# x loaded sooner at an image's stage boundaries, x1 kept in the image's place, ScalarE's row pass written contiguously

### What does this kernel compute?

```python
# layer 0
x = x + conv_block(gn(x))      # silu(conv1x1), depthwise 1x1/3x3/5x5, pointwise, silu, + y, silu,
                               # channel attention, 7x7 spatial attention, group norm, silu
# layer 1
y      = gn(x)
hidden = einsum(y, w_hidden)                 # 64 -> 304 channels
q, k, v, v_value = split(depthwise3x3(hidden), 4)
# 8x8 patches: rfft2 of q, k, v; three outputs of amplitudes and phases; irfft2; LayerNorm over channels
x = x + einsum(concat(v_value * out1, v_value * out2, v_value * out3), w_proj)
```

### What does the change do?

Four things.

- At the joint of two images, SyncE loads the first two chunks of the next image's x as soon as the last row pass has read `xraw` (`yp_done`), ahead of the last output stores. `image_done` is given when those stores have been issued; SyncE itself still waits for them to land before it goes on.
- In the residual stage, only x chunks 0 to 3 go to `xring`; chunk j from 4 on is loaded into the place of chunk j-4 in `img`, added there and stored from there. A chunk's load is issued when the chunk whose place it takes has been added (`added`), before that chunk's store.
- At the end of that stage, patch row 0 is loaded once chunks 0 to 11 are stored, ahead of the stores of chunks 12 to 15, without its top row, which VectorE writes into `xraw` from the mean; the top pad row of `x1d` is no longer stored. VectorE waits for all x1 stores before it writes that row and gives `layer1_ready`.
- `normalise_rows` writes `ynorm` contiguously and reads `xraw` in steps of a row; before, it read contiguously and wrote in steps of 8 elements.

The choice of a loop's first place (`head_slot`) stands in both kernels alike.

```diff
             with sp.Fori(0, B) as b:
-                sp.wait_ge(image_done, b + 1)
...
-                for k in range(2):
-                    load_x(k, k)
...
-                def load_again(j, k):
+                def chunk_at(j, q, ring):
+                    half = slice(64 * q, 64 * q + 64)
+                    return pairs(xring[half, (j + 1) % 4, :]) if ring else img[half, bass.ds(j * 8 - 32, 8), :]
+
+                def load_again(j, k, ring=False):
 
                     for q in range(2):
-                        sp.dma_start(pairs(xring[64 * q:64 * q + 64, k, :]),
-                                     xv[q, :, bass.ds(j * 8, 8), :]).then_inc(xr_sems[k], 16)
-
-                def store_x1(j, k):
+                        sp.dma_start(chunk_at(j, q, ring), xv[q, :, bass.ds(j * 8, 8), :]).then_inc(xr_sems[k], 16)
+
+                def added(j):
+
                     for par in range(2):
                         sp.wait_ge(x1_done[par], b * (UNITS // 2) + j * 2 + 2)
...
-                with sp.Fori(0, N_CHUNKS // 4 - 1) as i:
+                for j in range(4):
+                    added(j)
+                    load_again(4 + j, (j + 1) % 4)
+                    store_x1(j, (j + 1) % 4, ring=True)
+                with sp.Fori(1, N_CHUNKS // 4 - 1) as i:
                     for j in range(4):
-                        k = (j + 1) % 4
-                        store_x1(i * 4 + j, k)
-
-                        sp.wait_ge(st3_done, b * UNITS + i * 16 + (4 * j + 4))
-                        sp.wait_ge(x1_stored[k], b * 128 + i * 32 + 32)
-                        load_again(i * 4 + (j + 4), k)
-                for j in range(4):
-                    store_x1(N_CHUNKS - 4 + j, (j + 1) % 4)
-                sp.wait_ge(pad_done, b + 1)
-
-                for k in range(4):
-                    sp.wait_ge(x1_stored[k], b * 128 + 128)
-                for r in (H + 1, 0):
...
+                        added(i * 4 + j)
+                        load_again(i * 4 + (j + 4), (j + 1) % 4)
+                        store_x1(i * 4 + j, (j + 1) % 4)
...
+                for k in range(4):
+                    sp.wait_ge(x1_stored[k], b * 128 + 96)
                 load_rows(0)
+                for j in range(4):
+                    added(N_CHUNKS - 4 + j)
+                    store_x1(N_CHUNKS - 4 + j, (j + 1) % 4)
                 for k in range(2):
                     load_residual(k, k)
+                for k in range(4):
+                    sp.wait_ge(x1_stored[k], b * 128 + 128)
+                sp.wait_ge(pad_done, b + 1)
+                sp.dma_start(x1d[bass.ds(b, 1), :, H + 1:H + 2, :].rearrange("o c r w -> (o c) (r w)"),
+                             padrow[:, :]).then_inc(pad_stored, 16)
+                sp.wait_ge(pad_stored, b * 16 + 16)
+                sp.wait_ge(ln_ready, b + 1)
                 load_next(following, 0)
...
+                sp.wait_ge(yp_done, b * PROWS + PROWS)
+                for k in range(2):
+                    load_x(following, k, k)
                 for k in range(2):
                     store_rows(PROWS - 2 + k, k)
+                sp.sem_inc(image_done, 1)
                 for k in range(2):
                     sp.wait_ge(st_sems[k], b * 512 + 512)
-
-                sp.sem_inc(image_done, 1)
+                sp.sem_inc(image_stored, 1)
...
-                    i = fn(ynorm[p0:p1, k, a, w0:w0 + W, :].rearrange("p w r -> p r w"), xraw[p0:p1, a],
+                    i = fn(ynorm[p0:p1, k, a, w0:w0 + W, :], xraw[p0:p1, a].rearrange("p r w -> p w r"),
                            ACT.Identity, bias=shift[p0:p1], scale=cols[p0:p1, 23:24])
...
-                bodies(dve, residual0, N0, 1, 16, peel=16)
+                bodies(dve, residual0, N0, 1, 16, peel=32)
...
+                for k in range(4):
+                    dve.wait_ge(x1_stored[k], b * 128 + 128)
+                v.tensor_copy(xraw[0:64, 0, 0, :], mean[0:64].to_broadcast([64, W]))
```

More of the change, by code:

```diff
@@ L195, in build @@
         image_done = sem("image_done")
+        image_stored = sem("image_stored")
         x_in_sems = [sem(f"x_loaded{k}") for k in range(2)]
@@ L380, in _, with load_x @@
                 load_next(slice(0, 1), j)
+            def load_x(image, j, k):
+                xi = x_in[image].rearrange("o c (i q) w -> (o q) c i w", q=2)
+                for q in range(2):
+                    sp.dma_start(img[64 * q:64 * q + 64, bass.ds(j * 8, 8), :],
+                                 xi[q, :, bass.ds(j * 8, 8), :]).then_inc(x_in_sems[k], 16)
+            for k in range(2):
+                load_x(slice(0, 1), k, k)
             with sp.Fori(0, B) as b:
-                sp.wait_ge(image_done, b + 1)
                 xv = x_in[bass.ds(b, 1)].rearrange("o c (i q) w -> (o q) c i w", q=2)
[L385 to L388, removed]
-                for k in range(2):
-                    load_x(k, k)
                 with sp.Fori(1, N_CHUNKS // 2) as i:
@@ L395, in _ @@
                         sp.wait_ge(y_done, b * UNITS + i * 8 + (4 * k - 7))
-                        load_x(i * 2 + k, k)
+                        load_x(bass.ds(b, 1), i * 2 + k, k)
                 sp.wait_ge(red_done, b * UNITS + UNITS)
@@ L410, in store_x1 @@
-                def store_x1(j, k):
+                        sp.dma_start(chunk_at(j, q, ring), xv[q, :, bass.ds(j * 8, 8), :]).then_inc(xr_sems[k], 16)
+                def added(j):
                     for par in range(2):
                         sp.wait_ge(x1_done[par], b * (UNITS // 2) + j * 2 + 2)
+                def store_x1(j, k, ring=False):
                     for q in range(2):
                         sp.dma_start(x1v[q, :, bass.ds(j * 8, 8), :],
-                                     pairs(xring[64 * q:64 * q + 64, k, :])).then_inc(x1_stored[k], 16)
+                                     chunk_at(j, q, ring)).then_inc(x1_stored[k], 16)
@@ L418, in _ @@
                 sp.wait_ge(sac_done, b + 1)
                 for j in range(3):
-                    load_again(j, j + 1)
+                    load_again(j, j + 1, ring=True)
                 for par in range(2):
                     sp.wait_ge(out2_done[par], b * (UNITS // 2) + UNITS // 2)
-                load_again(3, 0)
-                with sp.Fori(0, N_CHUNKS // 4 - 1) as i:
-                    for j in range(4):
-                        k = (j + 1) % 4
-                        store_x1(i * 4 + j, k)
-                        sp.wait_ge(st3_done, b * UNITS + i * 16 + (4 * j + 4))
-                        sp.wait_ge(x1_stored[k], b * 128 + i * 32 + 32)
-                        load_again(i * 4 + (j + 4), k)
@@ L442, in _ @@
-                sp.wait_ge(ln_ready, b + 1)
+                load_again(3, 0, ring=True)
+                for j in range(4):
[3 more added lines that the diff above has]
+                with sp.Fori(1, N_CHUNKS // 4 - 1) as i:
+                    for j in range(4):
+                        added(i * 4 + j)
+                        load_again(i * 4 + (j + 4), (j + 1) % 4)
+                        store_x1(i * 4 + j, (j + 1) % 4)
@@ L447, in load_rows @@
                     for half, a, dy in ((0, 0, 0), (1, 0, 1), (0, 1, 2), (1, 1, 2)):
-                        sp.dma_start(xraw[64 * half:64 * half + 64, a],
-                                     sv[:, bass.ds(j * 8 + dy, 8), :]).then_inc(xp_done, 16)
+                        top = 1 if isinstance(j, int) and j == 0 and dy == 0 else 0
+                        sp.dma_start(xraw[64 * half:64 * half + 64, a, top:P],
+                                     sv[:, bass.ds(j * 8 + (dy + top), P - top), :]).then_inc(xp_done, 16)
                 def store_rows(j, k):
@@ L977, in residual0 @@
                         pool.wait_ge(gs_done, b * UNITS + m + 1)
-                        xs = xring[:, (t // 4 + 1) % 4, 512 * (t % 4):512 * (t % 4) + 512]
-                        tt(xs, xs, gring[:, s % 4, :], ALU.add).then_inc(x1_done[1], 1)
+                        xs = (pairs(xring[:, (t // 4 + 1) % 4, 512 * (t % 4):512 * (t % 4) + 512])
+                              if s < 16 else unit(m - 16))
+                        tt(xs, xs, pairs(gring[:, s % 4, :]), ALU.add).then_inc(x1_done[1], 1)
                 bodies(pool, residual0, N0, 0, 16, peel=16)
@@ L1200, in _, with x_unit @@
                 small(v.tensor_tensor(cols[:, 34:35], gn_b, cols[:, 33:34], ALU.subtract))
-                def x_unit(s):
-                    t = s % 16
-                    return xring[:, (t // 4 + 1) % 4, 512 * (t % 4):512 * (t % 4) + 512]
+                def x_unit(m, s):
+                    return (pairs(xring[:, (s // 4 + 1) % 4, 512 * (s % 4):512 * (s % 4) + 512])
+                            if s < 16 else unit(m - 16))
                 def residual0(m, s, g):
@@ L1212, in residual0 @@
                         dve.wait_ge(gs_done, b * UNITS + m + 1)
[L1213 removed]
+                        v.tensor_tensor(x_unit(m, s), x_unit(m, s), pairs(gring[:, s % 4, :]),
```

(3 more changed lines are left out.)

3 lines of the change are left out of this document (removed).

### Where does the old version spend its time?

How to read it: one execution, slowest core, us unless ns; L and a number is a source line. 1 busy time by engine, 2 the same in 40 slices (tenths; PEclk the granted TensorE clock), 3 DMA queues, 4 the chain that set the end, 5 groups by cost and what they waited for, 6 DMA issues and landing times.

```text
span 28631.2 us, 398486 instructions
## 1 busy us (share of the span) xinstructions
PE 25972.5 (91%) x108858; PEld 15841.0 (55%) x108858; DVE 24261.6 (85%) x45752; ACT 19333.8 (68%) x32088; POOL 1432.6 (5%) x1028
## 2 busy tenths in 40 slices
PE   6699996999969999699996999969999699996999
PEld 2466644666446664466644666446664466644666
DVE  6699986999869998699986999869998699986998
ACT  4577765777657776577765777557775577766776
POOL 0100001000010001100011000110001100011000
PEclk9899998999989999899998999989999899998999
DMA  2222212222122221322113221132211321113221
GB/s 49 68 47 46 47 31 71 47 45 47 27 71 47 45 47 27 75 46 48 43 26 77 45 47 43 27 75 46 47 43 27 80 47 45 39 26 80 47 45 40
DMA packets 1186123, 1378.47 MB, mean 48 GB/s; under 512 B 52266, under 2 KB 1118870, under 8 KB 1118998
## 3 DMA queue, kind: packets, MB, share of 16 engines
q1 hardware_dynamic: 1185687, 1373.67, 20.8%
HBM read 1102.53 MB, written 270.86 MB: 48 GB/s over the span
## 4 chain that ended last, share of the span: by engine, by line
issue 84%; PE 8%; DMA 3%; POOL 2%; ACT 2%; SPq 1%; ACTq 0%; DVE 0%; POOLq 0%; DVEq 0%
DMA x_scratch<-arena 2%; PE psum L660 2%; POOL arena L959 2%; PE psum L681 1%; PE psum L632 1%; ACT arena L840 1%; PE psum L610 1%; PE psum L707 1%; PE psum L661 1%; PE psum L633 1%; SPq L407 0%; PE psum L665 0%; ACT arena L807 0%; ACT arena L906 0%; SPq L414 0%
## 5 line engine op out<-in xcount | busy, mean ns | idle before, releaser
L660 PE MATMUL psum<-WA,arena 128*128 128x304 f32 x24576 | 7091.5, 425 | 269.4 <-ACT arena L840 238.3
L660 PEld LDWEIGHTS psum<-WA,arena 128*128 128x128 f32 x24576 | 4595.3, 190 | 2190.2 <-issue 670.6
L889 ACT ACTIVATE arena<-arena 128x304 f32<-128x304 f32 x3072 | 1403.3, 457 | 2897.3 <-DVE arena L1321 2897.3
L840 ACT ACTIVATE arena<-arena,cols 64x2048 f32<-64x2048 f32 (+1 forms) x768 | 3196.6, 4164 | 134.8 <-DMA arena<-x_scratch 128.1
L1147 DVE SCALAR_TENSOR_TENSOR arena<-arena,tap_w 128x512 f32<-128x512 f32 x4096 | 3094.7, 756 | 145.4
L850 ACT ACTIVATE arena<-psum 128x304 f32<-128x304 f32 x4096 | 1529.7, 425 | 2030.2 <-PE psum L665 2024.1
L661 PE MATMUL psum<-WB,arena 128*128 128x304 f32 x8192 | 2770.7, 420 | 0.0
L1239 DVE SCALAR_TENSOR_TENSOR arena<-arena 80x1216 f32<-80x1216 f32 (+1 forms) x2048 | 2164.9, 1096 | 246.6 <-ACT arena L857 245.6
L681 PE MATMUL psum<-arena,FR 128*80 128x304 f32 x6144 | 2136.6, 430 | 186.6 <-ACT arena L850 166.3
L1286 DVE TENSOR_TENSOR arena<-psum,param 80x304 f32<-80x304 f32 x2048 | 961.8, 471 | 1542.9 <-PE psum L681 1499.5
L681 PE MATMUL psum<-arena,FI 128*80 128x304 f32 x6144 | 2153.3, 432 | 114.6 <-ACT arena L906 108.7
(11 more groups left out here) (163 smaller groups left out, 43396.0 us busy)
## 6 DMA issues: line engine op xcount, KB each, us to landing
arena<-x_scratch SPq DMA_DIRECT2D x1024, 512.0 KB, 7.4
arena<-in_x SPq DMA_DIRECT2D x800, 512.0 KB, 6.2
x_scratch<-arena SPq DMA_DIRECT2D x256, 512.0 KB, 6.8
arena<-x_scratch SPq DMA_DIRECT2D x512, 256.0 KB, 3.9
out<-arena SPq DMA_DIRECT2D x512, 256.0 KB, 3.3
arena<-band_scratch SPq DMA_DIRECT2D x8, 1344.0 KB, 5.7
band_scratch<-arena SPq DMA_DIRECT2D x1, 1344.0 KB, 4.8
x_scratch<-padrow SPq DMA_DIRECT2D x16, 64.0 KB, 2.0
```

Of the source, the lines that this page charges most:

```text
L660: mm(o, pixels(q, slice(0, 128), 0, dx), WA[:, dx, :], start=(dx == 0), stop=False)
L840: i = fn(ynorm[p0:p1, k, a, w0:w0 + W, :].rearrange("p w r -> p r w"), xraw[p0:p1, a], ACT.Identity, bias=shift[p0:p1], scale=cols[p0:p1, ...
```

### How fast was the old version?

| what | us |
|---|---|
| median of three runs | 28,628.43 |
| lowest and highest run | 28,617.42 and 28,642.73 |
| the profiled execution | 28,632.99 |
| its span, first to last instruction | 28,631.2 |
| TensorE busy over the span | 25,972.5 (91%) |
| VectorE busy | 24,261.6 (85%) |
| ScalarE busy | 19,333.8 (68%) |
| GpSimd busy | 1,432.6 (5%) |

### What did the forecast say?

TensorE was taken to bound layer 1, waits for transfers the residual stage, and the joints to cost their whole length. 281 + 516 + 25 + 65 = 887 us off 28,633 gave 27,746, range 27,490 to 28,290.

### Did it help?

The edit saved 1.6% of the run time.

| | before | after |
|---|---|---|
| median of 4 runs, us | 28,628.47 (28,617.42 to 28,642.73) | 28,175.54 (28,167.14 to 28,189.27) |
| ratio, 95% interval | | 0.9842 [0.9825, 0.9859] |
| profiled execution, us (span) | 28,633.0 (28,631.2) | 28,189.27 (28,187.5) |

The change gains 453 us, 1.6%. The forecast was 27,746, a gain of 887: the time is inside the range, but it lies next to the rival in which the row pass gains nothing (28,287), 430 us from the forecast.

What follows compares the result with a forecast made beforehand.

Steps and rivals of the forecast that it cites:

- the rival in which the row pass gains nothing: ScalarE's row pass: stepped reading costs as much as stepped writing, pass stays at 4.16 us; 28,287 us, chance 0.20.
- residual stage and its end: Residual stage up to the row pass: loads no longer wait for stores, row pass begins 35.2 us sooner per image; 281 us.
- row passes in layer 1: ScalarE in layer 1: a pass under 3.27 us stops lengthening TensorE's steps, 2.08 us a row, 31 rows, 8 images; 516 us.
- first-row passes: Patch row 0, before any matmul: three passes in series, each 1.06 us shorter, 8 images; 25 us, between 0 and 51.
- joint: Between two images: no wait for landed output stores or for x, 9.3 us at each of 7 places; 65 us.
- the middle, 3.1 us: ScalarE's row pass: price taken for the stepped read, between 2.03 and 4.16 us.
- upper end of 4.16: ScalarE's row pass: same price as before the change, 4.16 us, if a step costs the same on either side.
- the lower bound: ScalarE's row pass: price when contiguous on both sides, 2.03 us, from 0.862 ns an element.
- Any pass under 3.27 us removes that whole: Layer 1: a pass fitting ScalarE's 3.27 us of idleness removes the 2.08 us a row that passes cost TensorE.
- all at 209: Residual stage: loads and stores all run at 209 GB/s, stage as long as before; 28,027 us, chance 0.12.
- all at 379: Residual stage: all transfers run at 379 GB/s once the queue never empties; 27,498 us, chance 0.15.
- the rival on the other side: ScalarE's row pass becomes dearer, outweighing the transfers' 346 us from 4.61 us on; 29,900 us at 6.3 us, chance 0.10.

Runs made afterwards that it cites:

- flat pass: The changed kernel with the row pass reading and writing contiguously, leaving out the rearrangement inside a patch row: 27,634.45 us, 0.9655.
- old pass: The changed kernel with the row pass as before the change (contiguous read, stepped write), all else as changed: 28,242.32 us, 0.9868.
- four slices: The changed kernel with a patch row's stepped passes cut so each of its four steps carries a quarter, from the second row on: 27,749.89 us, 0.9694.
- kernel with late stores: The changed kernel with the stores of chunks 0 to 11 issued only after the residual stage's last load: 28,225.5 us, 0.9856.

### Why was the prediction half right?

Its terms, against what the traces of before and after show (means over the images, times their number):

| term | forecast, us | measured, us |
|---|---|---|
| residual stage and its end | 281 | 8 x 42.3 = 338 |
| row passes in layer 1 | 516 | 8 x 6.4 = 51 |
| first-row passes | 25 | 8 x 0.53 = 4 |
| joint | 65 | 7 x 7.63 = 53 |
| sum | 887 | 446 (profiled executions: 444) |

Of the 6.4 us an image in layer 1, the steps give 9.8, and the stretch behind the last step's first matmul takes 3.3 back, at a mean granted clock of 0.67 instead of 0.73. The misses of the first two terms have opposite signs (338 for 281, 51 for 516), so the sum hides 57 us of the row pass's miss by luck. That the time is inside the range is owed to the rival in which the pass gains nothing, which set the range's upper end.

**The failed step is the price of the stepped row pass.** "Neither row is nearer in kind, so I take the middle, 3.1 us": it is 4.02, next to the upper end of 4.16. The middle mattered because the pass pays off in full only below 3.27 us, and the middle of the two bounds lay just under that threshold and the upper bound well over it. A value between bounds on either side of a threshold isn't a compromise; it is a choice of one side, and the other side, given 0.20, is what came. The flat pass shows that two stepless sides cost 2.09, as the lower bound said (2.03); the old pass shows 4.17 for a write in 32-byte steps; the change shows 4.02 for a read in 1 KB steps. So here a read in steps costs nearly what a write in steps does; the side and the length of a step changed together, and no run separates them.

The Trainium skill ("Advanced Engine Details and Errata", SBUF Cachelines) says that accesses to a different 16-byte line each pay; the 4.02 beside the flat pass's 2.09 agrees with that. The Trainium skill ("Vector Engine (DVE) Microarchitecture Reference", Measured stream behaviour on trn2) has hops of 4 KiB on one source cost VectorE less than short steps on the destination; by that ratio the pass would have been an estimated 2.9 us. ScalarE's 4.02 differs, and the measurement decides.

**What the pass would be worth was right.** "Any pass under 3.27 us removes that whole" holds in the flat pass and in the four slices, which pay the stepped price and still get 426 us. From before to the flat pass layer 1 loses 8 x 70.2 = 562 us; the term was 516, from the steps of one patch row times 31, and layer 1's first four steps, in which the flat pass saves 8.3 us an image, are not in it.

**The transfers were undersized.** No load waits for a store any more, and the queue stays full; that part stands. But the forecast added the loads' time and the stores' time. The single rates were right (215 and 368 in the kernel with late stores), their sum wasn't: mixed, a pair of 2.097 MB takes 7.0 us from addition to addition instead of 7.79, and the stage went from 10.3 us a chunk to that. Why a mixed queue moves more than the two in turn stays open. The rivals "all at 209" and "all at 379" are both out. The Trainium skill ("SBUF — State Buffer", Door 1: The DMA port swizzle) has 196 GB/s at 1 MiB for 64 partitions. The loads' 215 is near that; the stores' 368, from 64 partitions too, differ, and the measurement decides.

**The stage's end** was near (27.7 us from the use of the last chunk's load to the row pass, 26.3 forecast), with VectorE's wait for the stores as the last to end. What the forecast didn't ask is whether the early load of patch row 0 shortens anything: before it was 26.9, and with the load moved behind the stores it is 25.3.

**The joint** went as forecast: no wait for x, no wait for landed stores. It is 7.6 us and not 9.3, mainly because the last stores' issue takes 2.30 us where it took 1.43, and VectorE begins 0.32 behind it.

The pass was not dearer, so the rival on the other side never came near its 4.61 us.

### What carries over to other kernels?

Where a gain hangs on a duration falling below a slack that the trace shows (3.27 us here), look first whether the work can be spread so that its known price fits: four slices at the stepped price gave 426 us, and the other way of striding 55 to 77. Putting the steps on the source instead of the destination only moved the cost here. Let loads and stores alternate in one full queue rather than reserve time for each, and put a store ahead of the load that follows it when the stores' landing ends the stage.

### What did the runs show of the hardware?

- ScalarE on 2048 fp32 a partition: 2.09 us contiguous on both sides, 4.02 read in steps of 1 KB, 4.17 written in steps of 32 bytes. With 64 or 128 partitions it is the same (4,022 and 4,016 ns).
- In steps of 1 KB, slices of 512, 1024, 1536 and 2048 elements took 1.29, 2.19, 3.11 and 3.86 to 4.02 us, so cutting a pass costs about 0.4 us a cut.
- Loads alone 215 GB/s, stores alone 368, alternating 310.
- Where layer 1 runs out and TensorE waits for VectorE, the mean granted clock differs from image to image (0.65 to 0.86), and the same 209 matmuls take 71.9 to 61.3 us.
- SyncE's issue of a pair of transfers grew from 1.5 us in the earlier trace rows to about 3 in the full queue. Three issues on end from the middle of the changed kernel's residual stage:

```profile
4563.44 2.86 SPq L422 DMA_DIRECT2D x_scratch<-arena  x2
4566.87 3.12 SPq L413 DMA_DIRECT2D arena<-in_x  x2
4570.36 3.01 SPq L422 DMA_DIRECT2D x_scratch<-arena  x2
```

A load and a store together take some 6 of the 7.0 us of a chunk to issue; whether that limits the flow or follows from the full queue was not tried.
